# A two-layer compressed interaction network on one core: spread by parts, moved q steps, the z copy on VectorE, and TensorE's loop turned

## Chip, cores and metric

One Trainium2 chip, one core. The metric is the device time of one execution in microseconds, as the median of the runs shown. The kernel is written engine by engine: TensorE (PE, its weight loads PEld), VectorE (DVE), ScalarE (ACT), GpSimd (POOL) and SyncE (SP, which issues the transfers) each have a program of their own, and semaphores order them.

## What is computed

For 512 rows of 40 fields by 32 channels, two attention layers. Cut to what matters:

```python
for wq, wk, wv, cw in params:              # two layers, 200 outputs each
    x0_wk, x0_wv, xi_wq = inputs * wk, inputs * wv, res * wq
    phi = jnp.einsum('bfk,bgk->bkfg', x0_wk, xi_wq)
    alpha = jax.nn.softmax(phi, axis=2)    # over the 40 fields f
    x = alpha * jnp.transpose(x0_wv, (0, 2, 1))[:, :, :, None]
    out = jnp.einsum('bkc,cj->bjk', x.reshape(Bb, Kk, -1), cw[0])
    outs.append(out)
    res = out
return jnp.concatenate(outs, axis=1).sum(axis=-1)
```

The second layer's output is only wanted summed over k, so its weighted exponentials are summed over k first (the z of the kernel) and go through the weights cw1 once at the end.

## The kernel before

The 512 x 32 pairs (b, k) form 128 tiles of 128 rows. One step t works on several tiles at once: the first layer of tiles t+2 to t+5, the second layer's exponentials of tile t, the softmax denominators of tile t-1, the k sums of tiles t-1 and t-2, and the store of z of tile t-2. A step has two halves, h = 0 and 1, each with ten "chunks" of arguments.

Per step the places that matter here are these.

- **TensorE.** `arg_chunk` (L320) makes one chunk of arguments in one of three banks of psA, and waits until ScalarE has emptied the bank (`exp_done`): chunk 1 of a half uses the bank of chunk 9 of the half before. `sums` (L336) adds the exponentials into psS. `spread` (L347) multiplies the reciprocal, held as three bf16 parts in r_part, by a 0/1 matrix into psB: two column halves by three parts, six matmuls, four times a step, called (h, p) = (0,0), (0,1), (1,0), (1,1). `l0_transpose` (L381) transposes the first layer's weighted exponentials in four rounds through psM, of which round 3 (four chunks) reuses the bank of round 1. `l0_product` (L389) and `l0_ksum` (L395) follow. `ksum` (L362, L367) sums over k into psZ; its h = 0 waits for the second normalise and for `z_copied`.
- **VectorE.** `reciprocal` (L757) of psS, then its three parts (L761 to L767, counted by `part_step`, four to a tile), four `normalise` (L772), each of which waits for its spread. `q_stage` 1 (L747, L748) and 2 (L751, L752) form the second layer's query terms of tile t+2 with two casts of ScalarE between them (`q_cast` 1, L543, L544). Further: first-layer maxima, sum (L727), reciprocal (L733).
- **ScalarE.** the exponentials (L508), the copies of the transposes (`chunk_copy`, L519), `z_copy` (L557: psZ to zS), the casts, the first layer's exponential (L513).
- **SyncE.** per step 16 loads of a_diag (L213), two of q_st (L225), the store of z (L233, L236), the store of the query parts (`write_q`, L219), in odd steps `write_a` (L207). Near the end it loads the weights cw1 in two large pieces (L262), and after the last steps z comes back (`load_z`, L268, L270) for the closing products (L492, L482).

All engines run steps -6 to 3 and 122 to 129 unrolled, and steps 4 to 121 in a hardware loop of two steps, 59 times (`tiles_of`, L178). The loop of every engine goes back at the end of an odd step; on TensorE that is behind spread (1,1).

Of the kernel before, what the change touches and what calls it, by code (L numbers as in the profile page):

```python
# [6 lines left out]
G = J  # L7
P = 128
TILES = B * K // P
# [40 lines left out]
def cin_kernel(nc, x_rows, x_units, w_rows, wv_units, cw0, cw1, ident_d, sum_f, bcast_k, sum_k, col_mask, diag_m, out):  # L50
# [3 lines left out]
    with ExitStack() as ctx:  # L54
# [116 lines left out]

        def tiles_of(engine, body, between=None):
# [17 lines left out]
        def _(sp):  # L190
# [51 lines left out]
            def body(t, s):  # L242
# [9 lines left out]
                if live(t + 2):  # L252
                    store_ks(t + 2)
                if live(t - 2):
                    store_z(t - 2, s, t + 2 if s == 0 and not isinstance(t, int) else None)
                if live(t + 2):
                    write_q(t + 2, s)
# [53 lines left out]
        def _(pe):  # L311
# [87 lines left out]
            def body(t, s):  # L399
                T = t + 3  # L400
                s_of[0] = 1 - s
                for h in range(2):
                    n = 2 * t + h
                    e = (2 * s + h) % 4

                    def chunks(*cs):
                        if live(t):
                            for c in cs:
                                arg_chunk(n, c, h, s)

                    if h == 0 and live(t):
                        group_ready(t, s)
                    chunks(0, 1)
                    if h == 0 and live(t + 2):
                        l0_ksum(t + 2)
                    chunks(2)
                    if h == 0:
                        if live(t - 1):
                            sums(t - 1, 1, (e + 3) % 4)
                        if live(t - 2):  # L420
                            ksum(t - 2, 1, s, (e + 1) % 4)
                        chunks(3, 4, 5)
                        if live(T):
                            l0_transpose(T, 0)
                            l0_transpose(T, 1)
                        if live(t - 1):
                            spread(t - 1, 0, 0)
                        chunks(6)
                        if live(T):
                            l0_transpose(T, 2)  # L430
                            l0_transpose(T, 3)
                        chunks(7)
                        if live(T):
                            l0_product(T, 0, 2)
                        chunks(8)
                        if live(T):
                            l0_product(T, 2, 4)
                        if live(t - 1):
                            spread(t - 1, 0, 1)
                        chunks(9)  # L440
                        if live(T):
                            l0_product(T, 4, 5)
                    else:
                        if live(t):
                            sums(t, 0, (e + 3) % 4)
                        if live(t - 1):
                            ksum(t - 1, 0, 1 - s, (e + 1) % 4)
                            spread(t - 1, 1, 0)
                        chunks(3, 4, 5)
                        if live(T):  # L450
                            l0_product(T, 5, 7)
                        chunks(6)
                        if live(T):
                            l0_product(T, 7, 9)
                        chunks(7)
                        if live(T):
                            l0_product(T, 9, 11)
                        chunks(8)
                        if live(T):
                            l0_product(T, 11, NCH0)  # L460
                        chunks(9)
                        if live(t - 1):
                            spread(t - 1, 1, 1)

            def between(t):
                if t == FIRST:
                    pe.wait_ge(loaded, 16 * N_CONST)
                if t == 0:
                    pe.wait_ge(bck_ready, 1)

            tiles_of(pe, body, between)
# [3 lines left out]
            pe.wait_ge(loaded_cw1, 48)  # L475
            for n in range(B // P):
# [25 lines left out]
        def _(act):  # L502
# [49 lines left out]
            def z_copy(T, s):  # L552

                act.wait_ge(z_done, 2 * T + 2)
                if pos(T - 1):
                    act.wait_ge(z_stored[s], 16 * Z_DMAS * (T // 2))
                nc.scalar.copy(zS[:, s], psZ[:, 0:2 * G]).then_inc(z_copied, 1)  # L557

            def body(t, s):
                T = t + 3  # L560
                for h in range(2):
# [8 lines left out]
                    if h == 0:  # L570
# [12 lines left out]
                        if live(t - 2):  # L583
                            z_copy(t - 2, s)
# [3 lines left out]
                    else:  # L588
                        if live(t + 2):
                            q_cast(t + 2, s, 1)  # L590
# [108 lines left out]
        def _(dve):  # L699
# [73 lines left out]

            def body(t, s):
                r = live(t - 1)
                if r:
                    reciprocal(t - 1)
                    normalise(t - 1, 0, 0, 2 * (1 - s))
# [96 lines left out]
```

## Time and profile before

| | us |
|---|---|
| three runs: lowest, median, highest | 2839.99, 2844.2, 2844.56 |
| the profiled execution: its own time | 2851.44 |
| its span | 2849.5 |
| TensorE busy, share of span | 2702.4, 95% |
| VectorE busy | 2107.5, 74% |
| ScalarE busy | 1877.5, 66% |
| GpSimd busy | 1899.0, 67% |

The profiled execution lies 7.2 us above the median; a difference worked out in it is taken over to the median as it is. Busy time of TensorE counts a matmul from its start to a modelled end, and since matmuls overlap, a short wait between two can hide in it. So the distance between starts is what to read.

### The profile page before, as it was taken

Reading aid. Unit: us, or ns where it says so; the run is one execution under the profiler, and the core shown is the slowest. Engines: PE = TensorE matmul, PEld = TensorE weight load, DVE = VectorE, ACT = ScalarE, POOL = GpSimd, SP = SyncE. Lnnn points to the kernel's source line nnn. Section 1 sums busy time; section 2 is a strip of 40 time slices with the busy share of each in tenths; the row PEclk is TensorE's granted clock in tenths of the full one; section 3 lists DMA queues with packets and bytes.
Section 4 is the critical chain, followed back from the end, with each engine's and each line's share of the span. In section 5 each row is a group of like instructions: output and inputs, shape, how many; then the busy total and the mean of one; then the engine's idle time right before and its main releaser. Section 6 shows DMA issues by size and latency. Waiting matters only on the chain.

```text
span 2849.5 us, 103040 instructions
## 1 busy us (share of the span) xinstructions
PE 2702.4 (95%) x34688; PEld 2206.9 (77%) x34688; DVE 2107.5 (74%) x2697; ACT 1877.5 (66%) x4353; POOL 1899.0 (67%) x1353
## 2 busy tenths in 40 slices
PE   3899999999999999999999999999999999999679
PEld 3678787878777878787787778787878787887479
DVE  4678887888777878787878778787878787876500
ACT  2677777776767676767676767676777777775322
POOL 6777777777777777777777776767676767673000
PEclk8999999999999999999999999999999999999889
DMA  5222222222222222222222222222222222223494
GB/s 155 67 57 54 54 54 55 54 54 53 56 53 54 53 55 54 57 50 57 52 59 48 60 49 60 48 61 48 61 47 61 48 61 47 60 54 85 89 168 86
DMA packets 418487, 177.96 MB, mean 62 GB/s; under 512 B 338771, under 2 KB 417683, under 8 KB 417811
## 3 DMA queue, kind: packets, MB, share of 16 engines
q1 hardware_dynamic: 418442, 177.34, 27.5%
q8 instruction: 31, 0.51, 0.1%
q14 instruction: 14, 0.11, 0.0%
HBM read 96.39 MB, written 80.77 MB: 62 GB/s over the span
## 4 chain that ended last, share of the span: by engine, by line
PE 80%; ACT 8%; issue 6%; SPq 2%; DMA 2%; DVE 1%; POOL 1%; ACTq 0%; DVEq 0%; POOLq 0%
PE psM L389 18%; PE psS L336 16%; PE psA L320 14%; PE psZ L362 12%; PE psB L347 8%; ACT E L508 5%; ACT y0T L519 3%; PE psZ L482 3%; PE psM L381 3%; PE psZ L367 3%; PE psM L395 2%; PE psM L492 1%; DMA cw_sb<-cw 1%; SPq L270 1%; SPq L213 1%
## 5 line engine op out<-in xcount | busy, mean ns | idle before, releaser
L508 ACT ACTIVATE E<-psA 128x400 f32<-128x400 f32 x2560 | 1174.2, 507 | 527.0 <-PE psA L320 513.0
L772 DVE TENSOR_TENSOR E<-E,psB 128x2000 f32<-128x2000 f32 x512 | 1138.3, 2223 | 360.9 <-PE psB L347 360.9
L320 PE MATMUL psA<-q_st,a_diag 128*128 128x200 bf16 x5120 | 746.7, 252 | 24.0 <-ACT E L508 13.6
L389 PE MATMUL psM<-cw_sb,y0T 124*128 124x200 f32 (+1 forms) x3328 | 732.9, 341 | 0.0
L660 POOL TENSOR_TENSOR arg<-arg,rec 128x1600 f32<-128x1600 f32 x128 | 368.5, 2879 | 452.3 <-DVE rec L733 452.3
L320 PEld LDWEIGHTS psA<-q_st,a_diag 128*128 128x128 bf16 x5120 | 510.2, 119 | 158.2 <-ACT E L508 65.4
L389 PEld LDWEIGHTS psM<-cw_sb,y0T 124*128 124x128 f32 (+1 forms) x3328 | 534.5, 192 | 0.3 <-ACT y0T L519 0.2
L336 PE MATMUL psS<-E,ones_f 128*32 128x200 f32 x10240 | 491.1, 337 | 0.1
L662 POOL TENSOR_TENSOR arg<-arg,s 128x1600 f32<-128x1600 f32 x128 | 467.4, 3651 | 10.0
L336 PEld LDWEIGHTS psS<-E,ones_f 128*32 128x32 f32 x10240 | 306.6, 110 | 122.2 <-issue 0.6
L362 PE MATMUL psZ<-E,v_st 128*32 128x200 f32 x8192 | 396.1, 334 | 5.0 <-DVE E L772 5.0
L642 POOL TENSOR_TENSOR arg<-arg,m 128x1600 f32<-128x1600 f32 x128 | 368.7, 2881 | 21.4 <-POOL arg L638 20.2
L347 PE MATMUL psB<-r_part,bck 128*128 128x200 bf16 x3072 | 352.2, 251 | 26.9 <-DVE E L772 11.1
L638 POOL TENSOR_TENSOR arg<-s 128x1600 f32<-128x1600 f32 x128 | 369.6, 2888 | 0.1
L347 PEld LDWEIGHTS psB<-r_part,bck 128*128 128x128 bf16 x3072 | 245.6, 98 | 128.7 <-issue 94.5
L362 PEld LDWEIGHTS psZ<-E,v_st 128*32 128x32 f32 x8192 | 266.2, 110 | 88.4 <-DVE E L772 6.6
L381 PE MATMUL psM<-ident,arg 128*124 128x128 f32 (+1 forms) x1664 | 257.1, 282 | 63.8 <-DMA cw_sb<-cw 31.3
L727 DVE TENSOR_REDUCE sum<-arg 128x40 f32<-128x1600 f32 x128 | 232.9, 1820 | 85.7 <-ACT arg L513 85.7
L519 ACT COPY y0T<-psM 124x512 f32<-124x512 f32 (+1 forms) x512 | 248.7, 521 | 64.5 <-PE psM L381 64.4
L621 POOL TENSOR_TENSOR v_st<-big,wv_mask 128x256 f32<-128x256 f32 (+1 forms) x512 | 220.9, 464 | 59.3 <-PE psZ L367 59.3
L381 PEld LDWEIGHTS psM<-ident,arg 128*124 128x124 f32 (+1 forms) x1664 | 186.8, 141 | 94.1 <-ACT y0T L519 39.0
L757 DVE RECIPROCAL psS<-psS 128x200 f32<-128x200 f32 x128 | 181.3, 1417 | 59.7 <-PE psS L336 59.7
(47 smaller groups left out, 1971.9 us busy)
## 6 DMA issues: line engine op xcount, KB each, us to landing
q_st<-q_parts SPq DMA_DIRECT2D x256, 200.0 KB, 3.6
a_diag<-a_parts SPq DMA_DIRECT2D x2048, 3.8 KB
q_parts<-q_out SPq DMA_DIRECT2D x128, 250.0 KB, 2.0
E<-z_dram SPq DMA_DIRECT2D x16, 1000.0 KB, 12.3
q_parts<-q_out SPq DMA_DIRECT2D x128, 100.0 KB, 2.0
z_dram<-zS SPq DMA_DIRECT2D x512, 25.0 KB, 1.6
z_dram<-zS SPq DMA_DIRECT2D x512, 12.5 KB, 1.4
q_parts<-q_out SPq DMA_DIRECT2D x128, 50.0 KB, 1.8
```

Source lines behind the costliest of these rows:

```text
L320: mm = nc.tensor.matmul(psA[:, bank, j * G:(j + 1) * G], a_diag[:, s, u, :, fa], q_st[:, s, u, :], start=True, stop=True)
L336: mm = nc.tensor.matmul(psS[32 * ul:32 * ul + 32, 0:G], ones_f[:, h], E[:, e, fa, ul * G:(ul + 1) * G], start=h == 0 and fa == 0, stop=h = ...
L347: mm = nc.tensor.matmul(psB[:, j * G:(j + 1) * G], bck[:, h, 2 * p + j, :], r_part[:, n, :], start=n == 0, stop=n == 2)
L362: nc.tensor.matmul(psZ[32 * fa:32 * fa + 32, a * G:(a + 1) * G], v_st[:, s, unit(h, ul), fa, :], E[:, e, fa, ul * G:(ul + 1) * G], start=h ...
L381: mm = nc.tensor.transpose(psM[0:n, bank, (c - lo) * P:(c - lo + 1) * P], arg0[:, s_of[0], c * CH0:c * CH0 + n], ident[:])
L389: mm = nc.tensor.matmul(psM[:, 0, 0:J], y0T[0:n, c, :], cw0_sb[0:n, c, :], start=i == 0, stop=i == NCH0 - 1)
L508: nc.scalar.activation(E[:, e, c // 2, (c % 2) * 2 * G:(c % 2 + 1) * 2 * G], psA[:, ARG_BANK[c], 0:2 * G], ACT.Exp).then_inc(exp_done, 1)
L638: nc.gpsimd.tensor_tensor(a3, s0[:, s, 0].unsqueeze(2).to_broadcast((P, F, F)), s0[:, s, 1].unsqueeze(1).to_broadcast((P, F, F)), ALU.mult ...
L642: nc.gpsimd.tensor_tensor(a3, a3, m0[:].unsqueeze(2).to_broadcast((P, F, F)), ALU.subtract).then_inc(arg0_done, 1)
L660: nc.gpsimd.tensor_tensor(a3, a3, rec0[:].unsqueeze(2).to_broadcast((P, F, F)), ALU.mult).then_inc(norm0_done, 1)
L662: nc.gpsimd.tensor_tensor(a3, a3, s0[:, s, 2].unsqueeze(1).to_broadcast((P, F, F)), ALU.mult).then_inc(y0_done, 1)
L772: v.tensor_tensor(x, x, psB[:, 0:2 * G].unsqueeze(1).to_broadcast((P, FA, 2 * G)), ALU.mult).then_inc(norm_done, 1)
```

## The change

- In `spread` the loop over the three parts is now the outer one and the two column halves the inner one. Spread (0,0) waits for part 0, part 1 and part 2 apart (`part_step` 4t+1, 4t+3, 4t+4) in place of all at once; the other three spreads have no such wait.
- VectorE runs `q_stage` 1 between the reciprocal and the first normalise, and `q_stage` 2 between the first and the second. ScalarE's two casts for it move from the second half of the step to behind exponential 7 of the first half.
- `z_copy` moves from ScalarE to VectorE, behind the second normalise.
- SyncE issues `write_q` ahead of `store_z`.
- TensorE's loop is turned: a step is cut behind first-layer product 7 to 8 in its second half into `head` and `rest`, and one turn of the loop is rest, head, rest, head. The order of the matmuls is as before. The TensorE program waits once for all `z_copied` ahead of the closing products.

```diff
+            with engine.Fori(LOOP0 // 2, LOOP1 // 2) as pair:
+                for s in range(2):
+                    rest(pair * 2 + s, s)
+                    head(pair * 2 + s + 1, 1 - s)
...
             def spread(t, h, p):
                 i = 2 * t + h
-                pe.wait_ge(part_step, 4 * (t + 1))
                 if pos(2 * i + p):
                     pe.wait_ge(norm_done, 2 * i + p)
-                for j in range(2):
-                    for n in range(3):
+                for n in range(3):
+                    if h == 0 and p == 0:
+                        pe.wait_ge(part_step, 4 * t + (1, 3, 4)[n])
+                    for j in range(2):
                         mm = nc.tensor.matmul(psB[:, j * G:(j + 1) * G], bck[:, h, 2 * p + j, :], r_part[:, n, :],
-                                              start=n == 0, stop=n == 2)
+                                              start=n == 0 and j == 0, stop=n == 2, skip_group_check=True)
...
                         chunks(7)
-                        if live(t - 2):
-                            z_copy(t - 2, s)
+                        if live(t + 2):
+                            q_cast(t + 2, s, 1)
...
+            def z_copy(T, s):
+                dve.wait_ge(z_done, 2 * T + 2)
+                if pos(T - 1):
+                    dve.wait_ge(z_stored[s], 16 * Z_DMAS * (T // 2))
+                v.tensor_copy(zS[:, s], psZ[:, 0:2 * G]).then_inc(z_copied, 1)
```

TensorE at the point where the loop goes back, before (the loop's first instructions follow the branch; L326 and L317 are waits at the head of a step):

```order
L320 MATMUL psA<-q_st,a_diag 128x200 x2
L347 MATMUL psB<-r_part,bck 128x200 x6
L178 UNCONDITIONAL_BRANCH
L178 ISA
L326 ISA
L317 ISA
L320 MATMUL psA<-q_st,a_diag 128x200 x4
```

The same engine at its branch into the loop in the changed kernel (L337 is the chunk, L407 the first-layer product, L365 the spread, L360 its wait):

```order
L337 MATMUL psA<-q_st,a_diag 128x200 x2
L407 MATMUL psM<-cw_sb,y0T 128x200 x2
L195 UNCONDITIONAL_BRANCH
L195 ISA
L337 MATMUL psA<-q_st,a_diag 128x200 x2
L403 ISA
L407 MATMUL psM<-cw_sb,y0T 128x200 x2
```

The branch stood between a spread and a chunk; now it stands between a first-layer product and a chunk, inside the second half of a step.

VectorE in the loop behind the last part of the reciprocal, before (L772 normalise, L747 and L748 q stage 1):

```order
L767 TENSOR_TENSOR r_part<-psS,r_part 128x200
L770 ISA
L772 TENSOR_TENSOR E<-E,psB 128x5x400
L770 REGISTER_ALU
L772 TENSOR_TENSOR E<-E,psB 128x5x400
L745 ISA
L746 ISA
L747 REGISTER_ALU
L747 SCALAR_TENSOR_TENSOR qf<-qf,amn 128x200
L748 TENSOR_TENSOR qf<-qf,q_out 128x200
```

And in the changed kernel (L780 normalise, L755 and L756 q stage 1, L759 and L760 q stage 2, L786 the z copy):

```order
L755 SCALAR_TENSOR_TENSOR qf<-qf,amn 128x200
L756 TENSOR_TENSOR qf<-qf,q_out 128x200
L778 ISA
L780 TENSOR_TENSOR E<-E,psB 128x5x400
L758 REGISTER_ALU
L759 TENSOR_TENSOR q_out<-qf,q_out 128x200
L760 TENSOR_TENSOR q_out<-qf,q_out 128x200
L778 REGISTER_ALU
L780 TENSOR_TENSOR E<-E,psB 128x5x400
L783 ISA
L785 ISA
L786 COPY zS<-psZ 128x400
```

Two pairs of q operations now stand ahead of the first and of the second normalise, and the z copy behind the second.

## Rows read from the trace of the kernel before

**Rows 1.** Windows: us, busy of each engine, granted clock, DMA share, GB/s

```profile
1300.00:1600.00 300.00, 295.38 (x3913) 239.77 (x3906) 240.14 (x314) 212.26 (x496) 217.59 (x158) 1.00 0.24 55
```

**Rows 2.** Waits of the whole span: waiter, releaser, us, times, longest

```profile
PEld psB L347 <- issue: 94.5, 256, 2.8
...
PEld psA L320 <- ACT E L508: 65.4, 202, 0.7
...
PEld psM L381 <- ACT y0T L519: 39.0, 130, 0.7
...
PEld psB L347 <- DVE E L772: 19.6, 117, 0.2
```

**Rows 3.** Timeline, end of an odd step: start us, us, what, count

```profile
1417.85 0.69 PE L347 MATMUL psB<-r_part,bck 128*128 128x200 bf16 x6
...
1418.69 0.54 PE L320 MATMUL psA<-q_st,a_diag 128*128 128x200 bf16 x4 [0.15 <-ACT E L508]
```

**Rows 4.** Timeline, end of the next, even step

```profile
1438.00 0.34 PE L320 MATMUL psA<-q_st,a_diag 128*128 128x200 bf16 x2
...
1438.30 0.69 PE L347 MATMUL psB<-r_part,bck 128*128 128x200 bf16 x6
1438.42 0.51 ACT L508 ACTIVATE E<-psA 128x400 f32<-128x400 f32 x1
...
1438.82 0.54 PE L320 MATMUL psA<-q_st,a_diag 128*128 128x200 bf16 x4
```

**Rows 5.** The loop's line: TensorE's sequencer, ns min/median/max

```profile
L178 PEldq COMPARE_BRANCH  x59: 76/208/251, 199.8 to 2555.0; - x59
```

**Rows 6.** Timeline, second half of an odd step, where the branch goes

```profile
1414.08 1.72 ACT L508 ACTIVATE E<-psA 128x400 f32<-128x400 f32 x4 [0.67 <-PE psA L320]
...
1415.64 0.28 PEld L320 LDWEIGHTS psA<-q_st,a_diag 128*128 128x128 bf16 x2
```

**Rows 7.** Timeline around spread (0,0)

```profile
1403.95 0.37 DVE L767 TENSOR_TENSOR r_part<-psS,r_part 128x200 bf16<-128x200 f32 x1
1404.34 1.10 ACT L519 COPY y0T<-psM 124x512 f32<-124x512 f32 x2
1404.44 0.46 PEld L347 LDWEIGHTS psB<-r_part,bck 128*128 128x128 bf16 x6 [0.33 <-issue]
...
1405.17 2.24 DVE L772 TENSOR_TENSOR E<-E,psB 128x2000 f32<-128x2000 f32 x1 [0.85 <-PE psB L347]
...
1405.49 0.42 PEld L381 LDWEIGHTS psM<-ident,arg 128*124 128x124 f32 x4 [0.29 <-ACT y0T L519]
```

**Rows 8.** Timeline of the same step, second normalise to the k sums

```profile
1407.06 0.50 ACT L557 COPY zS<-psZ 128x400 f32<-128x400 f32 x1
...
1408.45 2.24 DVE L772 TENSOR_TENSOR E<-E,psB 128x2000 f32<-128x2000 f32 x1 [1.03 <-PE psB L347]
...
1410.60 0.42 DVE L747 SCALAR_TENSOR_TENSOR qf<-qf,amn 128x200 f32<-128x200 f32 x1
1410.94 0.36 DVE L748 TENSOR_TENSOR qf<-qf,q_out 128x200 f32<-128x200 f32 x1
1411.20 1.31 PEld L362 LDWEIGHTS psZ<-E,v_st 128*32 128x32 f32 x32
...
1411.34 0.36 ACT L543 CAST q_out<-qf 128x200 bf16<-128x200 f32 x1 [0.81 <-DVE qf L748]
1411.37 1.54 PE L362 MATMUL psZ<-E,v_st 128*32 128x200 f32 x32
...
1411.60 0.35 ACT L544 CAST q_out<-qf 128x200 bf16<-128x200 f32 x1
...
1411.99 0.37 DVE L751 TENSOR_TENSOR q_out<-qf,q_out 128x200 bf16<-128x200 f32 x1
1412.27 0.36 DVE L752 TENSOR_TENSOR q_out<-qf,q_out 128x200 bf16<-128x200 f32 x1
```

**Rows 9.** Groups by line: VectorE's copy from psZ, busy, mean ns

```profile
L819 DVE COPY zS<-psZ 128x200 f32<-128x200 f32 x4 | 1.5, 366 | 38.0 <-PE psZ L482 38.0
```

**Rows 10.** Timeline of the last steps, SyncE: weights, then z

```profile
2592.93 0.33 SPq L262 DMA_DIRECT2D big<-cw  x1
...
2671.25 0.32 SPq L262 DMA_DIRECT2D big<-cw  x1
...
2686.47 0.34 SPq L268 DMA_DIRECT2D E<-z_dram  x1
```

**Rows 11.** Timeline of the last steps, the engines around z's last copies

```profile
2682.22 0.49 ACT L557 COPY zS<-psZ 128x400 f32<-128x400 f32 x1 [4.27 <-PE psZ L367]
...
2687.02 2.24 DVE L772 TENSOR_TENSOR E<-E,psB 128x2000 f32<-128x2000 f32 x1 [0.86 <-PE psB L347]
...
2726.11 2.04 PE L492 MATMUL psM<-ident,E 128*125 128x128 f32 x8 [22.65 <-DMA arg<-z_dram]
```

More of the change, by code:

```diff
@@ L170, in cin_kernel, with turned_tiles_of @@
         block = ctx.enter_context(nc.Block())
+        def turned_tiles_of(engine, head, rest, between):
+            head(FIRST, FIRST % 2)
+            for t in range(FIRST, LOOP0):
+                rest(t, t % 2)
+                between(t)
+                head(t + 1, (t + 1) % 2)
+            with engine.Fori(LOOP0 // 2, LOOP1 // 2) as pair:
+                for s in range(2):
+                    rest(pair * 2 + s, s)
+                    head(pair * 2 + s + 1, 1 - s)
+            for t in range(LOOP1, END):
+                rest(t, t % 2)
+                between(t)
+                if t + 1 < END:
+                    head(t + 1, (t + 1) % 2)
         def tiles_of(engine, body, between=None):
@@ L397, in _, with chunks, head @@
             s_of = [0]
-            def body(t, s):
+            def chunks(t, s, h, *cs):
+                if live(t):
+                    for c in cs:
+                        arg_chunk(2 * t + h, c, h, s)
+            def head(t, s):
                 T = t + 3
                 s_of[0] = 1 - s
[L402 to L419, printed above, removed]
-                        if live(t - 2):
[L421 to L463, printed above, removed]
@@ new lines, in head @@
+                if live(t):
+                    group_ready(t, s)
+                chunks(t, s, 0, 0, 1)
+                if live(t + 2):
+                    l0_ksum(t + 2)
+                chunks(t, s, 0, 2)
+                if live(t - 1):
+                    sums(t - 1, 1, (2 * s + 3) % 4)
+                if live(t - 2):
+                    ksum(t - 2, 1, s, (2 * s + 1) % 4)
+                chunks(t, s, 0, 3, 4, 5)
+                if live(T):
+                    l0_transpose(T, 0)
+                    l0_transpose(T, 1)
@@ new lines, in head @@
+                if live(t - 1):
+                    spread(t - 1, 0, 0)
+                chunks(t, s, 0, 6)
+                if live(T):
+                    l0_transpose(T, 2)
+                    l0_transpose(T, 3)
+                chunks(t, s, 0, 7)
+                if live(T):
+                    l0_product(T, 0, 2)
+                chunks(t, s, 0, 8)
+                if live(T):
+                    l0_product(T, 2, 4)
+                if live(t - 1):
+                    spread(t - 1, 0, 1)
@@ new lines, in head @@
+                chunks(t, s, 0, 9)
+                if live(T):
+                    l0_product(T, 4, 5)
+                chunks(t, s, 1, 0, 1, 2)
+                if live(t):
+                    sums(t, 0, 2 * s)
+                if live(t - 1):
+                    ksum(t - 1, 0, 1 - s, (2 * s + 2) % 4)
+                    spread(t - 1, 1, 0)
+                chunks(t, s, 1, 3, 4, 5)
+                if live(T):
+                    l0_product(T, 5, 7)
+                chunks(t, s, 1, 6)
+                if live(T):
+                    l0_product(T, 7, 9)
@@ L465, in between, with rest @@
+            def rest(t, s):
+                T = t + 3
+                chunks(t, s, 1, 7)
+                if live(T):
+                    l0_product(T, 9, 11)
+                chunks(t, s, 1, 8)
+                if live(T):
+                    l0_product(T, 11, NCH0)
+                chunks(t, s, 1, 9)
+                if live(t - 1):
+                    spread(t - 1, 1, 1)
             def between(t):
@@ L467, in between @@
                     pe.wait_ge(loaded, 16 * N_CONST)
-                if t == 0:
+                if t == -1:
                     pe.wait_ge(bck_ready, 1)
-            tiles_of(pe, body, between)
+            turned_tiles_of(pe, head, rest, between)
             zb = E[:].rearrange("p (n s) a g -> p n (s a g)", n=2)
             pe.wait_ge(loaded_cw1, 48)
+            pe.wait_ge(z_copied, TILES)
             for n in range(B // P):
@@ L550, in a_casts @@
                 nc.scalar.copy(a_part[:, n], a_row[:]).then_inc(a_cast, 1)
[L552 to L557, printed above, removed]
             def body(t, s):
@@ L582, in body @@
                         chunks(7)
[L583 to L584 removed]
+                        if live(t + 2):
+                            q_cast(t + 2, s, 1)
                         if s == 1 and live(t + 3):
```

17 lines of the change are left out of this document (9 added, 8 removed).

## Prediction, made before the changed kernel was run

> **What bounds the kernel now.** I read the windows first, then the waits, then the timeline of two neighbouring steps. In a 300 us stretch of the steady part TensorE is busy for 295.4 us at a granted clock of 1.00, that is 2.4 GHz, and VectorE for 240 us, ScalarE for 212 us [rows 1]. So TensorE sets the pace, and a step gets shorter only where TensorE waits. The Trainium skill (Perfetto Trace Analysis, section Engine Utilization) warns that matmul busy time says little since matmuls are pipelined; the trace agrees, for the waits charged to the weight loads (94.5, 65.4, 39.0 and 19.6 us) [rows 2] are more than the 4.6 us per 300 that TensorE seems idle.
>
> A step has four short waits of TensorE. A: ahead of spread (0,0), 0.33 us in the row of the weight loads, for the last part of the reciprocal, which ends at 1404.32 [rows 7]. B: ahead of transpose round 3, 0.29 us, for ScalarE's copy [rows 7]. C: ahead of spread (1,1), for a normalise: its place is one chunk spacing, 0.17 us, behind chunk 9 at 1438.00, and it starts at 1438.30, so 0.13 us [rows 4]. D: at chunk 1 of a half, for the exponential of chunk 9. And E, every second step only: from spread (1,1) to the next chunk TensorE needs 0.84 us where the loop goes back [rows 3] and 0.52 us where it does not [rows 4].
>
> **The turned loop.** It takes away 0.84 - 0.52 = 0.32 us once per pair if the branch is hidden at its new place. TensorE's sequencer spends 208 ns in the branch, 59 times [rows 5]. In the old place the sequencer was held at the wait of spread (1,1), so only six matmuls of 0.09 us stood between the wait and the branch. In the new place the last wait ahead of it is that of chunk 6, for the exponential of chunk 3. Four exponentials start at 1414.08 and last 1.72 us together [rows 6], one is 0.5 us, so the first is done near 1414.6. The loads of chunk 7 come at 1415.64 [rows 6], 1.0 us later. The old trip from the spread's start to the chunk behind the branch was 0.84 us with more waits in it. It fits in 1.0, so I take all of it: 59 x 0.32 = **18.9 us gained**. Bounds: 0, and 18.9.
>
> The Trainium skill (Runtime: NRT & Kernel Launch, section Instruction fetch mechanics) says that a taken branch to a page outside the fetched window stalls until the page is there. By it the branch costs the same wherever it stands, and whether it is seen depends on the work queued ahead; if that work did not cover it, the sum above would be 0. That is rival 2.
>
> **Spread (0,0) by parts.** The first two matmuls need only part 0. The six would start about 0.25 to 0.33 us earlier and end 0.25 us earlier. But what is late next is wait B: round 3 needs ScalarE's second copy. The two copies start at 1404.34, at the end of ScalarE's own row of exponentials 3 to 5, and end at 1405.44, and TensorE's loads start at 1405.49 [rows 7]. Nothing in the change makes ScalarE earlier there. Wait A moves into wait B, which grows to about 0.55 us. **0 gained**; were B not there, 0.25 x 126 = 31 us.
>
> **q stages in VectorE's two waits.** Before the first normalise VectorE waits 0.85 us, before the second 1.03 us [rows 7, 8]. Stage 1 starts to start is 0.34 us, then 0.36 us long [rows 8]. It follows the last part (1403.95 plus about 0.4), so it is done near 1405.05; the first normalise can start there, the spread by then being done, and not later than its 1405.17. Stage 2 needs the two casts of ScalarE, which take the place of the z copy at 1407.06 [rows 8]: 0.26 us start to start and 0.35 long, done at 1407.67. Stage 2 then starts at 1407.72, 0.28 to the second, 0.36 long, done at 1408.36, against the second normalise's 1408.45 [rows 8]. It fits with 0.1 us left. ScalarE's chunk 8 exponential comes some 0.2 us later, and its reader is chunk 2 of the next half, far off. The casts no longer stand ahead of the first layer's exponential, so that, VectorE's sum, and the third normalise come over 1 us earlier, and wait C goes.
>
> Does that pay? Without C the spread starts at 1438.17, chunk 0 at 1438.69, chunk 1 at 1438.86. Chunk 1 needs the bank of chunk 9, whose exponential runs from 1438.42 for 0.51 us to 1438.93 [rows 4], plus 0.05 us to wake (1405.44 to 1405.49 in rows 7): 1438.98. Before, chunk 1 started at 1438.82 + 0.17 = 1438.99. Wait C turns into wait D: **0 gained**. If it paid in full: 0.13 x 126 = 16 us.
>
> **z copy on VectorE.** 200 columns from psZ take 0.37 us [rows 9], 2000 columns of a normalise 2.24 [rows 8], so a column costs 1.04 ns and 400 columns 0.37 + 0.21 = 0.58 us; ScalarE needs 0.50 [rows 8]. It starts where stage 1 stood, 1410.60, and ends at 1411.18. The k sum of half 0 now waits for it. Its weight loads started at 1411.20 and its matmuls at 1411.37 [rows 8]. With 0.05 us to wake the loads may start at 1411.23, which is 0.03 late for the loads and 0.14 early for the matmuls. I take 0; bounds 0 and 0.03 x 126 = 4 us lost. SyncE's store of z starts near 1411.2 in place of 1407.7; its 3.7 us, and `write_a`, end before the loads of a_diag at 1418.1. No cost in the loop.
>
> **The end.** Here SyncE is on the path: TensorE idles 22.65 us for z to come back [rows 11]. The store of tile 126 and the loads behind it wait for the z copy. On ScalarE this ended at 2682.71. On VectorE it stands behind the normalise of 2687.02, so it runs from 2689.2 to 2689.75 [rows 11], 7.0 us later. Taken off: by parts, the last spread matmul ends 0.34 us sooner after the last part in each of the last four steps, where wait A is not covered by B, 1.3 us together. Also taken off: about 2 us, since the second weights load, issued at 2671.25 [rows 10], still ran under the z loads from 2686.47 on and will be nearly through. Added: about 1.3 us because the first weights load at 2592.93 [rows 10] stands behind a z store that now ends later. Net 7.0 - 1.3 - 2 + 1.3 = **5 us lost**, bounds 0 and 9.
>
> **Sum.** -18.9 + 0 + 0 + 0 + 5 = -14 us: 2851.4 to 2837.5 for the profiled execution, and 2844.2 to **2830** for the median.
>
> **Rivals.** 1: the waits A or C pay after all, because ScalarE comes earlier than I think. For: two casts and a z copy change places on it. Against: in both places ScalarE only does what TensorE has just released. C alone gives 2830 - 16 = 2814, both 2783. 2: the branch is seen at the new place, or the loop gain is eaten by wait D: 2844.2 + 5 = 2849. Against it stands the 1.0 us of queued work. 3, the slower one: VectorE is late at the second normalise or at the z copy. Stage 2 now waits for ScalarE between two normalises, with 0.1 us left, and the z copy hands on to the k sum with 0.03 to 0.14 us left. If the casts end 0.4 us later than I put them (one more ScalarE operation ahead of them would do it), the normalise starts 0.3 late, the copy too, and TensorE waits 0.2 us a step: 25 us, 2855. It decides from about 0.25 us of lateness on, where the 14 us are used up. 4: the end costs 9 and not 5, with the rest as forecast: 2834, inside my own case.
>
> **How the numbers follow.** Forecast with rival 4: 0.64. Rival 1: 0.08. Rival 2: 0.15. Rival 3: 0.13. The range reaches from C alone paying, 2814, to rival 2, 2850; what is left out is most of rival 3 and the far part of rival 1. A measurement of this kernel can tell some 0.2%, 5.7 us, from no change, so faster means below 2838.5 and slower above 2849.9. The forecast and rival 1 are faster (0.72, less 0.01 for a dear end), rival 2 is the same but for its upper edge, rival 3 is slower: 0.71, 0.16, 0.13.
>
> **What the changed profile would show.** Right: spread (1,1) to the next chunk is alike in odd and even steps; the wait ahead of round 3 grows to 0.5 us; the waits of the spreads for normalise and parts vanish while that of chunk 1 for the exponential grows; a step is about 20.1 us throughout; the last z loads start some 5 us later, measured from the last normalises. Wrong: the k sum waiting for the z copy, the second normalise waiting for q stage 2, or a gap of 0.3 us at the chunk behind the new branch. The forecast fails if ScalarE's work ahead of round 3 or of chunk 1 shifts by more than 0.1 us either way.

## The result: slower by 8%

| | us |
|---|---|
| before: median of four runs (lowest, highest) | 2844.4 (2840.0, 2847.8) |
| after: median of four runs (lowest, highest) | 3078.9 (3077.2, 3080.8) |
| after / before, 95% interval | 1.083 [1.081, 1.084] |
| the profiled execution of after: its own time, its span | 3077.25, 3075.3 |

The forecast was 2830 us, with 2814 to 2850 as its range. The kernel became 234.5 us slower.

### The profile page after: what moved, and what is told of

Same layout as the page of the kernel before. It is cut to its first block, busy times and chain, and to the rows that moved or that the text cites. A ratio compares the mean times of both kernels' runs of the same rounds, so it can differ in the third digit from the quotient of the medians.

```text
span 3075.3 us, 103188 instructions
## 1 busy us (share of the span) xinstructions
PE 2745.9 (89%) x34688; PEld 2221.3 (72%) x34688; DVE 2453.5 (80%) x2825; ACT 1825.2 (59%) x4225; POOL 1930.3 (63%) x1353
## 4 chain that ended last, share of the span: by engine, by line
PE 59%; DVE 23%; issue 11%; ACT 2%; DMA 1%; SPq 1%; POOL 1%; DVEq 1%; POOLq 0%; ACTq 0%
PE psS L353 16%; PE psM L407 11%; PE psA L337 11%; DVE E L780 9%; PE psB L365 8%; DVE psS L765 6%; PE psZ L380 6%; PE psZ L499 3%; ACT E L525 2%; DVE qf L756 2%; DVE psS L771 2%; DVE r_part L769 2%; DVE r_part L773 2%; PE psM L413 1%; PE psZ L385 1%
## 5 line engine op out<-in xcount | busy, mean ns | idle before, releaser
L780 DVE TENSOR_TENSOR E<-E,psB 128x2000 f32<-128x2000 f32 x512 | 1137.9, 2222 | 324.8 <-PE psB L365 324.7
L337 PE MATMUL psA<-q_st,a_diag 128*128 128x200 bf16 x5120 | 769.5, 254 | 14.0 <-ACT E L525 3.5
L407 PE MATMUL psM<-cw_sb,y0T 124*128 124x200 f32 (+1 forms) x3328 | 732.5, 340 | 0.0
L668 POOL TENSOR_TENSOR arg<-arg,rec 128x1600 f32<-128x1600 f32 x128 | 368.9, 2882 | 557.9 <-DVE rec L741 557.9
L337 PEld LDWEIGHTS psA<-q_st,a_diag 128*128 128x128 bf16 x5120 | 515.9, 120 | 154.0 <-ACT E L525 62.7
L365 PE MATMUL psB<-r_part,bck 128*128 128x200 bf16 x3072 | 354.4, 251 | 214.7 <-DVE E L780 213.6
L407 PEld LDWEIGHTS psM<-cw_sb,y0T 124*128 124x128 f32 (+1 forms) x3328 | 533.9, 191 | 0.2 <-ACT y0T L536 0.2
L353 PE MATMUL psS<-E,ones_f 128*32 128x200 f32 x10240 | 514.4, 348 | 0.1
L670 POOL TENSOR_TENSOR arg<-arg,s 128x1600 f32<-128x1600 f32 x128 | 465.0, 3633 | 10.0
L365 PEld LDWEIGHTS psB<-r_part,bck 128*128 128x128 bf16 x3072 | 254.5, 98 | 298.2 <-DVE E L780 252.0
L353 PEld LDWEIGHTS psS<-E,ones_f 128*32 128x32 f32 x10240 | 315.8, 114 | 138.9 <-issue 6.0
L650 POOL TENSOR_TENSOR arg<-arg,m 128x1600 f32<-128x1600 f32 x128 | 376.2, 2939 | 21.4 <-POOL arg L646 20.2
L646 POOL TENSOR_TENSOR arg<-s 128x1600 f32<-128x1600 f32 x128 | 370.0, 2891 | 0.1
L399 PEld LDWEIGHTS psM<-ident,arg 128*124 128x124 f32 (+1 forms) x1664 | 186.7, 141 | 119.0 <-ACT y0T L536 68.7
L629 POOL TENSOR_TENSOR v_st<-big,wv_mask 128x256 f32<-128x256 f32 (+1 forms) x512 | 222.1, 464 | 62.6 <-PE psZ L385 62.6
L663 POOL TENSOR_TENSOR a_row<-a_row,a_part 128x80 f32<-128x80 f32 x128 | 43.8, 342 | 307.9 <-DVE amn L717 302.3
```

What stands on the lines that cost most here:

```text
L337: mm = nc.tensor.matmul(psA[:, bank, j * G:(j + 1) * G], a_diag[:, s, u, :, fa], q_st[:, s, u, :], start=True, stop=True)
L353: mm = nc.tensor.matmul(psS[32 * ul:32 * ul + 32, 0:G], ones_f[:, h], E[:, e, fa, ul * G:(ul + 1) * G], start=h == 0 and fa == 0, stop=h = ...
L399: mm = nc.tensor.transpose(psM[0:n, bank, (c - lo) * P:(c - lo + 1) * P], arg0[:, s_of[0], c * CH0:c * CH0 + n], ident[:])
L407: mm = nc.tensor.matmul(psM[:, 0, 0:J], y0T[0:n, c, :], cw0_sb[0:n, c, :], start=i == 0, stop=i == NCH0 - 1)
L646: nc.gpsimd.tensor_tensor(a3, s0[:, s, 0].unsqueeze(2).to_broadcast((P, F, F)), s0[:, s, 1].unsqueeze(1).to_broadcast((P, F, F)), ALU.mult ...
L650: nc.gpsimd.tensor_tensor(a3, a3, m0[:].unsqueeze(2).to_broadcast((P, F, F)), ALU.subtract).then_inc(arg0_done, 1)
```

## The profile after

The same 300 us as in [rows 1], in the windows of the changed kernel (us, then busy time and count of TensorE, its weight loads, VectorE, ScalarE, GpSimd, the granted clock, DMA share, GB/s):

```profile
1300.00:1600.00 300.00, 271.71 (x3572) 219.61 (x3573) 258.97 (x299) 187.83 (x437) 200.04 (x143) 0.99 0.22 50
```

TensorE starts 3572 matmuls where it started 3913, 9% fewer, at nearly the same granted clock (0.99, before 1.00). VectorE alone is busier than before (259.0 against 240.1 us), although it did fewer instructions in that time (299 against 314). So each of its instructions is longer. What TensorE waits for, the waits tell (waiter, releaser, us in total, times, longest), beside [rows 2]:

```profile
PEld psB L365 <- DVE E L780: 252.0, 127, 4.3
...
PEld psM L399 <- ACT y0T L536: 68.7, 253, 0.7
...
PEld psB L365 <- issue: 41.2, 129, 0.4
```

The first row stood at 19.6 us in [rows 2]. A spread now waits for a normalise 127 times, 2 us each, 252 us in all. That is 232 us more than before, about what the kernel lost. Which spread it is, (0,1), and why the normalise ahead of it is late, stands in the timeline of one step (start, duration, engine and line, what, the idle time before it):

```profile
1496.37 2.88 POOL L650 TENSOR_TENSOR arg<-arg,m 128x1600 f32<-128x1600 f32 x1 [0.17 <-POOL arg L646]
1496.52 0.37 DVE L775 TENSOR_TENSOR r_part<-psS,r_part 128x200 bf16<-128x200 f32 x1
1496.75 0.68 PE L365 MATMUL psB<-r_part,bck 128*128 128x200 bf16 x6
...
1496.91 2.56 DVE L755 SCALAR_TENSOR_TENSOR qf<-qf,amn 128x200 f32<-128x200 f32 x1
...
1499.39 0.52 DVE L756 TENSOR_TENSOR qf<-qf,q_out 128x200 f32<-128x200 f32 x1
...
1499.83 2.23 DVE L780 TENSOR_TENSOR E<-E,psB 128x2000 f32<-128x2000 f32 x1
...
1502.11 0.46 PEld L365 LDWEIGHTS psB<-r_part,bck 128*128 128x128 bf16 x6 [1.96 <-DVE E L780]
```

Spread (0,0) is done at 1497.43, so the first normalise (L780) could start then. It starts at 1499.83, because q stage 1 stands ahead of it: L755 takes 2.56 us, in [rows 8] it took 0.42. It ends at 1499.47, 0.22 us behind the end of GpSimd's L650 (1496.37 + 2.88 = 1499.25). The next step has it the other way around:

```profile
1515.91 2.88 POOL L646 TENSOR_TENSOR arg<-s 128x1600 f32<-128x1600 f32 x1
...
1517.69 0.37 DVE L771 TENSOR_TENSOR psS<-psS,r_part 128x200 f32<-128x200 f32 x1
...
1518.85 0.43 DVE L755 SCALAR_TENSOR_TENSOR qf<-qf,amn 128x200 f32<-128x200 f32 x1
1518.96 3.05 POOL L650 TENSOR_TENSOR arg<-arg,m 128x1600 f32<-128x1600 f32 x1 [0.17 <-POOL arg L646]
...
1519.19 3.04 DVE L756 TENSOR_TENSOR qf<-qf,q_out 128x200 f32<-128x200 f32 x1
...
1522.16 2.23 DVE L780 TENSOR_TENSOR E<-E,psB 128x2000 f32<-128x2000 f32 x1
```

L755 ran before GpSimd's L650 had begun and took 0.43 us; the second one, L756, was caught instead and took 3.04, to 1522.23, again 0.22 us behind L650's end at 1522.01. L771, as wide and with as many inputs, ran in the middle of GpSimd's L646 in 0.37 us. Its difference: one input is in PSUM (psS), while L755 and L756 read both from SBUF. Its result goes to PSUM as well, but that is not what counts: L775, in the step above, reads psS and writes to SBUF, and it took 0.37 us while GpSimd's L650 ran. Over the whole run (minimum/median/maximum ns, first and last start):

```profile
L755 DVE SCALAR_TENSOR_TENSOR qf<-qf,amn x128: 425/1752/3708, 39.6 to 2852.4; 128x200 f32<-128x200 f32 x128
...
L756 DVE TENSOR_TENSOR qf<-qf,q_out x128: 355/559/3715, 43.2 to 2852.8; 128x200 f32<-128x200 f32 x128
...
L771 DVE TENSOR_TENSOR psS<-psS,r_part x128: 374/374/375, 97.7 to 2912.3; 128x200 f32<-128x200 f32 x128
...
L775 DVE TENSOR_TENSOR r_part<-psS,r_part x128: 366/366/367, 98.5 to 2913.1; 128x200 bf16<-128x200 f32 x128
```

The groups by line give the mean, last figure ahead of the idle time:

```profile
L755 DVE SCALAR_TENSOR_TENSOR qf<-qf,amn 128x200 f32<-128x200 f32 x128 | 207.8, 1623 | 3.2 <-ACT qf L557 1.8
...
L756 DVE TENSOR_TENSOR qf<-qf,q_out 128x200 f32<-128x200 f32 x128 | 192.6, 1505 | 0.0
```

The two together take 400 us. At 0.42 and 0.36 us each [rows 8] they would take 100. It is stage 1 alone: the two instructions of stage 2, L759 and L760, keep means of 372 and 359 ns. Nothing in these views calls the extra time a wait: it is booked as busy time of VectorE.

**The theory** is this: a VectorE instruction that reads both inputs from SBUF can't run while a GpSimd instruction that reads SBUF runs, and waits for its end. Every long GpSimd instruction of a step reads SBUF, so that this condition matters is not shown here. **The rivals**: rival 3 of the prediction (VectorE is late because ScalarE's casts, or the z copy, come late), and that the turned loop or the spread by parts costs something.

## Experiments: which part of the change costs

Each of these adds parts of the change to the kernel before. Times are medians, with the ratio to the kernel before on the same chip and its interval.

**The turned loop alone.**

```diff
-            tiles_of(pe, body, between)
+            turned_tiles_of(pe, head, rest, between)
```

> The kernel before with TensorE's loop turned and nothing else. Port theory (VectorE's operations with both inputs in SBUF wait for a running GpSimd instruction that reads SBUF; this alone made the changed kernel slower): the loop keeps its own gain, 0.32 us for each of 59 turns, so about 2825 us. Rival (the turned loop is part of the loss, by waits at its new place): above 2844 us. The place to look at is the distance from spread (1,1) to the next chunk in the steps where the old loop went back: 0.52 us by the first, 0.84 us or more by the second.

Measured: 2826.3 us, 0.993 [0.991, 0.995], that is 15 to 25 us gained. The loop term of 18.9 us lies inside, so it held.

**The q steps alone**: VectorE's two stages, ScalarE's casts and `write_q` at their new places, nothing else.

```diff
+                if live(t + 2):
+                    q_stage(t + 2, s, 1)
                 if r:
                     normalise(t - 1, 0, 0)
+                if live(t + 2):
+                    q_stage(t + 2, s, 2)
...
                         chunks(7)
+                        if live(t + 2):
+                            q_cast(t + 2, s, 1)
```

> The kernel before with only the q stages of VectorE, ScalarE's two casts and SyncE's write_q moved. Port theory: it carries the whole loss, without the 19 us of the loop and the 5 us of the end: 3079 + 19 - 5, about 3093 us, with the two operations of stage 1 together at some 3 us where they took 0.8. Rival (the copy of z on VectorE, or the parts, made the loss): within 10 us of 2844.

Measured: 3080.2 us, 1.083 [1.080, 1.085], the whole loss, and with the z copy still on ScalarE and the loop as before. It is 13 us less than expected: alone the q steps cost 230 us, in the changed kernel 250 (against the run below in which GpSimd keeps clear of them); where the difference comes from stays open. As the cause of the loss, the second half of rival 3 (the z copy) and the other parts fall.

**All but the q steps** (loop, parts and z copy, the q stages at their old place).

> The changed kernel with the q stages, the casts and write_q where they were before; turned loop, spread by parts and the copy of z on VectorE stay. Port theory: the blind prediction holds for these parts, 2830 us (-19 for the loop, 0 for the parts, 0 in the loop and +5 at the end for the copy). Rival (copy of z on VectorE holds up the k sum): 3000 us or more, with waits of the k sum for the copy.

Measured: 2882.9 us, 1.012 [1.011, 1.014], 53 us above what I expected. The waits tell where they are:

```profile
PEld psB L365 <- DVE E L780: 90.6, 128, 2.6
```

At its old place q stage 1 stands behind the z copy on VectorE. The casts, ScalarE's first-layer exponential behind them, VectorE's sum and the third normalise all move back by the copy, and wait C, for that normalise, grows: spread (1,1) of one step shows it.

```profile
1453.58 0.46 PEld L365 LDWEIGHTS psB<-r_part,bck 128*128 128x128 bf16 x6 [0.64 <-DVE E L780]
```

So behind the z copy the q steps cost time that they do not cost at their new place.

**The spread by parts alone, and the z copy alone**, to bound each.

> The kernel before with only the spread by parts. My account (the wait ahead of spread (0,0) only moves into the wait ahead of transpose round 3, since ScalarE's copy comes when it comes): 2844 us, within 4. Rival (the wait is saved): 0.25 us in 126 steps, 2813 us. The distance from the first transpose of a step to the first product should be the same 2.67 us as before.

Measured: 2843.7 us, 0.999 [0.998, 1.000].

> The kernel before with only the copy of z on VectorE. From the run without the q moves (2883 us): the copy stands ahead of q stage 1 in VectorE's line, so the casts, the first layer's exponential, its sum and the third normalise all come 0.4 us later and the wait ahead of spread (1,1) grows by as much: 2844 + 0.4 x 122 + 5 at the end, about 2898 us. Rival (the k sum waits for the copy): the same time, but with the wait at the k sum. Blind prediction for this part: 2849 us.

Measured: 2907.3 us, 1.021 [1.020, 1.023]. Alone, the copy costs 60 us, and at the same place: its row of spreads that wait for the normalise has 76.2 us where [rows 2] has 19.6.

## Experiments: is it GpSimd

**Shorter GpSimd instructions.** The changed kernel, with each of the two long operations of GpSimd's `args0`, the product (L646) and the subtraction (L650) that make the first layer's arguments, done in four pieces. If VectorE waits for the running instruction, it then waits for a quarter of it.

```diff
-                nc.gpsimd.tensor_tensor(a3, a3, m0[:].unsqueeze(2).to_broadcast((P, F, F)), ALU.subtract).then_inc(arg0_done, 1)
+                for g in range(0, F, F // 4):
+                    x = slice(g, g + F // 4)
+                    last = nc.gpsimd.tensor_tensor(a3[:, x], a3[:, x], m0[:, x].unsqueeze(2).to_broadcast((P, F // 4, F)), ALU.subtract)
+                last.then_inc(arg0_done, 1)
```

> The changed kernel with GpSimd's two operations of args0 (128x1600, 2.9 us each) issued as four of 128x400 each, same values. Port theory: an operation of VectorE waits for at most one quarter, 0.75 us, so stage 1 takes at most 0.8 + 2 x 0.75 = 2.3 us and on average about 1.6 us where it took 3.1, and the time falls by 1 to 1.9 us a step: 2840 to 2950 us, about 2890. Rival (the order of the q operations itself costs, through the casts or the normalises waiting in line): no change, 3079 us.

Measured: 2904.6 us, 1.020 [1.018, 1.022]. Seven tenths of the 250 us that the next run wins back went with the length of GpSimd's instructions. q stage 1 in this kernel, by line (the last two figures ahead of the idle time are us in all and mean ns):

```profile
L761 DVE SCALAR_TENSOR_TENSOR qf<-qf,amn 128x200 f32<-128x200 f32 x128 | 97.2, 759 | 2.9 <-ACT qf L557 1.6
L762 DVE TENSOR_TENSOR qf<-qf,q_out 128x200 f32<-128x200 f32 x128 | 95.4, 745 | 0.0
```

Together 1.50 us on average, where they took 3.13 in the changed kernel; some 1.6 was expected. Part of the catching has moved: stage 2 now takes 631 and 700 ns on average, and in some 60 steps the k sum waits for the z copy (23.3 us in all).

**No overlap with `args0`.** The changed kernel as it is on TensorE, VectorE, ScalarE and SyncE. GpSimd does `args0` ahead of `weight0`, which scales the first layer's exponentials (L668, L670), once VectorE is through with q stage 2.

```diff
                 if live(t):
                     build_v(t, s)
+                if live(t + 5):
+                    if live(t + 2):
+                        pool.wait_ge(q_steps, Q_STEPS * (t + 3))
+                    args0(t + 5, 1 - s)
...
-                if live(t + 5):
-                    args0(t + 5, 1 - s)
```

> The changed kernel with GpSimd's args0 of a step put ahead of its weight0, behind a wait for the q stages of the step, so that GpSimd stands still while VectorE runs stages 1 and 2; nothing else differs. Port theory: stage 1 and 2 take their bare 0.34 + 0.36 and 0.28 + 0.36 us and the blind prediction comes true, 2830 us, 2820 to 2845. Rival (the placement of the q stages costs by itself, or GpSimd's chain becomes late for the transposes): above 2900 us.

Measured: 2828.9 us, 0.994 [0.992, 0.996]. All 250 us are gone, and the time is the one forecast for the changed kernel. In the 300 us window TensorE starts 3935 matmuls, before 3913. q stage 1, and its step in the timeline:

```profile
L757 DVE SCALAR_TENSOR_TENSOR qf<-qf,amn x128: 425/465/3709, 43.2 to 2606.2; 128x200 f32<-128x200 f32 x128
...
L758 DVE TENSOR_TENSOR qf<-qf,q_out x128: 456/461/3714, 46.9 to 2606.6; 128x200 f32<-128x200 f32 x128
```

```profile
1411.36 1.86 POOL L629 TENSOR_TENSOR v_st<-big,wv_mask 128x256 f32<-128x256 f32 x4 [1.08 <-PE psZ L385]
...
1412.64 0.43 DVE L757 SCALAR_TENSOR_TENSOR qf<-qf,amn 128x200 f32<-128x200 f32 x1
...
1412.98 0.47 DVE L758 TENSOR_TENSOR qf<-qf,q_out 128x200 f32<-128x200 f32 x1
...
1413.37 2.22 DVE L782 TENSOR_TENSOR E<-E,psB 128x2000 f32<-128x2000 f32 x1
...
1416.02 0.68 PE L365 MATMUL psB<-r_part,bck 128*128 128x200 bf16 x6
...
1416.28 0.36 DVE L762 TENSOR_TENSOR q_out<-qf,q_out 128x200 bf16<-128x200 f32 x1
...
1416.74 2.24 DVE L782 TENSOR_TENSOR E<-E,psB 128x2000 f32<-128x2000 f32 x1
...
1416.90 2.89 POOL L646 TENSOR_TENSOR arg<-s 128x1600 f32<-128x1600 f32 x1 [3.68 <-DVE q_out L762]
```

GpSimd starts `args0` 0.16 us behind the second normalise. That normalise has one input in PSUM and still takes its 2.24 us. GpSimd does not stand still during stage 1, though: it builds v (L629, four instructions of some 0.46 us), until 1411.36 + 1.86 = 1413.22. L758 ends at 1413.45, again 0.23 us behind GpSimd, and its minimum is 456 ns where it was 358 before. So short GpSimd instructions catch it too, and then the price is 0.1 us.

**Only GpSimd moved, in the kernel before.** The programs of the other four engines are those of before, whose q stages stand where they always stood. Only `args0` moves to where the run above has it, without the wait.

```diff
                 if live(t):
                     build_v(t, s)
+                if live(t + 5):
+                    args0(t + 5, 1 - s)
```

> The kernel before in everything but GpSimd's order: args0 right behind the building of v, so that its first operation starts at about the time at which VectorE does q stage 1 at its old place. Port theory: the first operation of stage 1 waits for most of GpSimd's 2.9 us, the casts, the first layer's exponential and the exponentials behind it come as much later, 2.3 to 2.9 us a step: 3120 to 3200 us. Rival (the new place of the q stages was the cause, not the overlap): within 30 us of 2846.

Measured: 3203.9 us, 1.126 [1.124, 1.128]. The time lies just above what I expected, but the instruction that is caught is not the one I named: GpSimd's first operation came ahead of the q stages, and its second meets the last operation of q stage 2.

```profile
1510.50 2.98 POOL L642 TENSOR_TENSOR arg<-arg,m 128x1600 f32<-128x1600 f32 x1 [3.01 <-DVE m L723]
```

```profile
1510.65 3.05 DVE L752 TENSOR_TENSOR q_out<-qf,q_out 128x200 bf16<-128x200 f32 x1
```

In [rows 8] this L752 took 0.36 us. In other steps it is L751 that is caught (its longest is 3045 ns). Their means over the run:

```profile
L752 DVE TENSOR_TENSOR q_out<-qf,q_out 128x200 bf16<-128x200 f32 x128 | 223.6, 1747 | 0.0
L751 DVE TENSOR_TENSOR q_out<-qf,q_out 128x200 bf16<-128x200 f32 x128 | 201.0, 1571 | 12.2 <-ACT q_out L544 12.2
```

Before, they were 361 and 362 ns. That is 2.6 us more in a step and 332 us over the run, against 356 us lost. The two need not be the same, for GpSimd's own chain comes later too, and the granted clock is lower here (0.950 over the run, before 0.984); the run doesn't divide these. What it shows is that a change on GpSimd alone makes a VectorE instruction of this step eight times as long.

## Experiments: what the small waits are worth

With the loss explained, the open question was whether the prediction's two terms of 0 (waits B and D only take over from A and C) could be turned into gains. These build on the turned loop and the parts. ScalarE's order in the first half was exponentials 3, 4, 5, copies 0 and 1, exponential 6, copy 2.

**Copies 0 and 1 ahead of exponential 5.**

```diff
-                        chunks(3, 4, 5)
+                        chunks(3, 4)
                         if live(T):
                             chunk_copy(T, 0)
                             chunk_copy(T, 1)
+                        chunks(5)
```

> The kernel before with the turned loop and the spread by parts, and ScalarE's first two copies of transposes put ahead of exponential 5 (3, 4, copy, copy, 5). If transpose round 3 is held only by ScalarE's second copy, this frees it 0.39 us earlier, and the parts now pay: 2844 - 19 - 0.39 x 122, about 2777 us. Rival (round 3 is held by something else): 2825 us.

Measured: 2819.8 us, 0.991 [0.989, 0.993], a miss by 43. Round 3 came earlier, but the first product then waits for copy 2, which is a new row:

```profile
PEld psM L407 <- ACT y0T L535: 41.3, 124, 0.3
```

**Copy 2 ahead of exponential 6 as well.**

> The kernel before with the turned loop, the spread by parts and ScalarE's order exponentials 3, 4, copies 0, 1, exponential 5, copy 2, exponential 6, copy 3. The run with only copies 0 and 1 moved freed transpose round 3 but left TensorE 0.28 + 0.08 us a step at the next product, for copy 2. If that wait goes too: a step 0.35 us shorter than its 20.10, 2820 - 0.35 x 122, about 2777 us. If another copy is still late: 2815 us.

Measured: 2792.6 us, 0.981 [0.980, 0.983], 16 above what I expected. The row of the first product is gone, which pays 27 us; part of it comes back as wait C (49.4 us where [rows 2] has 19.6).

**And TensorE's chunk 9 of the first half ahead of spread (0,1)**, so that wait D goes.

> As the run with all copies first, and chunk 9 of the first half put ahead of spread (0,1) on TensorE, so that its exponential is done when chunk 1 of the second half wants the bank. That wait is 0.26 us a step: 2777 - 32, about 2745 us. If the wait only moves on (spread (0,1) and the normalise behind it come 0.17 us later): 2777 us or more.

Measured: 2793.0 us, 0.981 [0.980, 0.983], 48 above what I expected. Nothing gained: wait D fell from 42.2 to 9.1 us, and the wait for the normalise rose from 49.4 to 81.0. It moved on to C.

**The copies early with the old spread**, to see what the parts bring once B is gone.

> As the run with all copies first, but with the old spread, which waits for all four steps of the reciprocal. With ScalarE out of the way the spread by parts should now be worth its 0.27 us a step: this run 2777 + 0.25 x 122, about 2808 us. If the parts are worth nothing there either: 2777 us.

Measured: 2795.8 us, 0.982 [0.980, 0.984], 3 us more than with the parts, where I expected 31 more. They are worth about nothing here too.

**All together**: the kernel without the overlap, with the copies and chunk 9 early.

> The whole change with GpSimd's args0 ahead of weight0 (the run at 2829 us), and the copies first and chunk 9 early on top. The same two gains as without the moved q stages: 2829 - 45 - 32, about 2752 us. If VectorE's fuller first half (copy of z by 0.1 us ahead of the k sum) now holds TensorE up: 2765 us or more.

Measured: 2798.7 us, 0.984 [0.982, 0.985], 47 above what I expected. Wait C is gone, and the k sum waits, as the second half of rival 3 had it. It waits for the second normalise and for the z copy behind it; the view puts the loads' wait down to the first and the matmuls' to the second:

```profile
PEld psZ L380 <- DVE E L784: 76.2, 130, 3.1
...
PE psZ L380 <- DVE zS L790: 27.2, 126, 2.9
```

**The z copy back on ScalarE, behind the casts.**

```diff
                         if live(t + 2):
                             q_cast(t + 2, s, 1)
+                        if live(t - 2):
+                            z_copy(t - 2, s)
```

> As the run with everything (2799 us), but the copy of z stays on ScalarE, behind the two casts. If the 0.37 us that the k sum waits in each step of that run is the copy on VectorE, it goes, and 5 us at the end with it: 2799 - 0.37 x 122 - 5, about 2749 us. If the k sum is held by the second normalise as well, the wait stays in part: 2775 to 2799 us.

Measured: 2771.6 us, 0.973 [0.972, 0.975]: faster than the kernel before by 2.7% and than the changed one by 10%, and 23 us above what I expected. The loads' wait of 76.2 us at the k sum is 7.4 us here and the matmuls' wait for the copy is gone, so both were the copy's. The window has 4056 matmuls where before had 3913:

```profile
1300.00:1600.00 300.00, 299.57 (x4056) 249.47 (x4046) 255.88 (x325) 213.52 (x512) 227.75 (x165) 1.00 0.24 55
```

## Why the prediction was wrong

**The step that failed** is the size of a term: "Stage 1 starts to start is 0.34 us, then 0.36 us long [rows 8]", so that it would be "done near 1405.05". From the start of stage 1 to the first normalise I allowed 0.70 us. It took 2.92 in the first step shown (1496.91 to 1499.83) and 3.31 in the next (1518.85 to 1522.16), and the two instructions took 1623 and 1505 ns on average over the run. The durations were right for the place they were read at, and I carried them to a place where GpSimd works. What they become there could be read from the trace of before. GpSimd's timeline in the very step of [rows 7, 8]:

```profile
1402.47 2.89 POOL L638 TENSOR_TENSOR arg<-s 128x1600 f32<-128x1600 f32 x1
1405.54 2.88 POOL L642 TENSOR_TENSOR arg<-arg,m 128x1600 f32<-128x1600 f32 x1 [0.17 <-POOL arg L638]
```

They run to 1405.36 and 1408.42. Stage 1 was to stand at 1404.35 to 1405.05 and stage 2 at 1407.72 to 1408.36: both inside. At the old place, 1410.60, neither runs. (In the changed kernel GpSimd and VectorE stand otherwise to each other, and only stage 1 is caught.) And in the prologue of before, both instructions of q stage 1 met such operations, in VectorE's and in GpSimd's timeline:

```profile
43.02 3.71 DVE L747 SCALAR_TENSOR_TENSOR qf<-qf,amn 128x200 f32<-128x200 f32 x1
...
46.65 3.04 DVE L748 TENSOR_TENSOR qf<-qf,q_out 128x200 f32<-128x200 f32 x1
```

```profile
42.62 3.88 POOL L662 TENSOR_TENSOR arg<-arg,s 128x1600 f32<-128x1600 f32 x1
...
46.47 3.00 POOL L638 TENSOR_TENSOR arg<-s 128x1600 f32<-128x1600 f32 x1
```

There the price stood, nine times the 0.42 us that I took. 42.62 + 3.88 = 46.50, and VectorE's operation ends at 46.73; the next pair ends at 49.47 and 49.69. The minimum, median and maximum of L747, 419, 420 and 3709 ns, would have led to it.

The Trainium skill (SBUF — State Buffer, section Who interferes with whom) has the rule: a VectorE instruction with two SBUF inputs contends with a GpSimd instruction that reads SBUF, whoever issues first holds the shared ports for its whole instruction, and the other blocks fully. For VectorE the trace agrees: 3.04 us for the one caught behind, 0.43 for the one that came first, 374 to 375 ns in all 128 cases for the one with an input in PSUM. GpSimd's L650, second in turn behind L755, shows only 0.17 us more (3.05 against 2.88), though L755 ran on for 0.32 us from L650's recorded start. I hadn't weighed the rule.

**Rival 3** had the sign and the engine, VectorE late at a normalise, but the second one, where it was the first. Its mechanism, ScalarE's casts being late, was wrong (in the changed kernel VectorE waited for them 5 times, 12.8 us in all), and its price of 25 us was a tenth. Its other half, the k sum that waits for the z copy, shows in two runs: the one with all edits together, where taking the copy off VectorE gained 27 us, and, in some 60 steps, the one with GpSimd's work in pieces. In the kernel without the overlap it shows once, 2.9 us.

**The terms that held**, as the run without the overlap and the changed kernel show them:

- The loop. In the changed kernel odd and even steps are alike (spread to chunk 0.51 us here, 0.51 and 0.52 a step earlier and later); chunk 9, spread (1,1) and the next chunk:

```profile
1511.94 0.34 PE L337 MATMUL psA<-q_st,a_diag 128*128 128x200 bf16 x2
...
1512.12 0.68 PE L365 MATMUL psB<-r_part,bck 128*128 128x200 bf16 x6
...
1512.63 0.66 PE L337 MATMUL psA<-q_st,a_diag 128*128 128x200 bf16 x4
```

  From the spread to the chunk are 0.51 us, forecast 0.52, and 0.84 in [rows 3]. Rival 2, the branch seen at its new place, falls.
- Wait A into wait B: the row of the spreads' loads (issue) fell from 94.5 to 41.2 us, and that of round 3 rose from 39.0 to 68.7. Nothing gained, as said.
- Wait C into wait D: the spread follows chunk 9 by 0.18 us (1511.94, 1512.12), where [rows 4] has 0.30. Wait D, 42.2 us with the turned loop alone, is 63.8 in the run without the overlap. The experiments with the copies show it from the other side: most of each wait removed turned up in the next.
- Stage 2 with 0.1 us left: without the overlap its last operation ends at 1416.64 and the spread at 1416.70, and the normalise starts at 1416.74. It fits exactly.
- The z copy: 568 ns on average in the changed kernel, forecast 0.58 us. The k sum starts 1.71 us behind the sums (1417.94, 1419.65), before 1.72 (1409.65, 1411.37).

**The end** was mis-sized as well. I put 5 us lost. From the last normalise to the first closing transpose it was 28.5 us before (2697.61 to 2726.11); in the changed kernel it is 25.0 and in the one without the overlap 28.1. So that run's 2828.9 us beside the forecast of 2830 is in part luck: the end cost nothing where 5 us had been put, and the whole gained 18 us on its chip where 14 were forecast. Here is the end of the run without the overlap, in the timelines of SyncE and TensorE:

```profile
2655.78 0.32 SPq L279 DMA_DIRECT2D big<-cw  x1
...
2674.20 0.34 SPq L285 DMA_DIRECT2D E<-z_dram  x1
```

```profile
2705.35 2.04 PE L509 MATMUL psM<-ident,E 128*125 128x128 f32 x8 [22.28 <-DMA arg<-z_dram]
```

The loads of z do start later, as forecast. But the second weights load is issued 18.4 us ahead of them where it was 15.2 [rows 10], and from the first z load to the transpose it takes 31.2 us where it took 39.6 [rows 10, 11]. In the changed kernel the two are 21.4 and 27.5:

```profile
2903.69 0.32 SPq L279 DMA_DIRECT2D big<-cw  x1
...
2925.09 0.34 SPq L285 DMA_DIRECT2D E<-z_dram  x1
```

```profile
2952.59 2.04 PE L509 MATMUL psM<-ident,E 128*125 128x128 f32 x8 [19.11 <-DMA arg<-z_dram]
```

Where I had put "about 2 us" for z loads that no longer run beside the weights, 8.4 and 12.1 us stand. That it is the weights is argued from these rows; no run tries it by itself.

## What to carry to other kernels

A duration belongs to the place where it was read. Before an instruction of VectorE with both inputs in SBUF is moved, lay GpSimd's timeline beside its old and its new place; if one of GpSimd's long operations lies over the new one, the price is the rest of that operation. Minimum, median and maximum of a line show in the trace at hand whether it ever happens: here a maximum of nine times the median was no outlier, it was the price. And where several waits of a few tenths of a microsecond follow each other, removing one pays only up to the next: here the loop and the copies gained 1.9%, and with the q steps, chunk 9 and GpSimd's order on top it came to 2.7%.

## What the runs showed of the hardware

That the wait is counted as busy time of the waiting instruction, and that no view names its cause, was new to me: the page of the profile shows VectorE at 80% and L755 at a mean of 1623 ns, and only GpSimd's rows at the same microsecond explain it. The caught instruction ends 0.22 or 0.23 us behind GpSimd's in all the pairs worked out here. It holds for `scalar_tensor_tensor` with a per-partition operand (L755) as for `tensor_tensor` (L756). Whether moving one input to PSUM would free it was not tried; the evidence for that is L771, L775 and the normalises, which keep their durations. In the other direction GpSimd loses little: L650 took 3.05 us in the step where it began during L755, and 2.88 in the other; the longest of all 128 took 3.07.
